# Moving the copy of the transposed probabilities from VectorE to ScalarE, and the next row maximum behind the softmax division

### What does this kernel compute?

```python
xn = layernorm(x)                                    # 8192 rows of 4096
y  = conv1d(xn, conv_w) + conv_b                     # 3 taps, 4096 -> 3072
q, k, v = split(y, 3)                                # blocks of 128 rows
qh, kh, vh = q@wq + bq, k@wk + bk, v@wv + bv         # 16 heads of 64
p  = softmax(causal(qh*scale @ kh.T))                # per block and head, 128x128
o  = ((p @ vh) @ wo + bo) @ proj_w + proj_b
w  = softmax(xn @ router_weight.T + router_bias); top 8 of 64 kept
g  = silu(xn * sum(w) + w @ expert_bias)
x  = x + o * g
```

### What does the change do?

The copy of `pPT` is an activation with the function Copy on ScalarE in place of a tensor copy on VectorE. In the loop it stands ahead of the exponential of the same pass, in the same block of ScalarE code. On VectorE, the row maximum of quad Q now stands behind the sums and multiplications of quad Q-1, instead of ahead of them. Behind the loop the last two copies are on ScalarE too, each in a block of its own.

```diff
@@ st_pte
-                cPTe.add(e.tensor_copy(pTs[:, sB:sB + 512], p_pT[:, sB:sB + 512]), 1)
+                cPTe.add(e.activation(pTs[:, sB:sB + 512], p_pT[:, sB:sB + 512],
+                                      AF.Copy), 1)
@@ the loop over Q
                     @DV
                     def _(e, Q=Q, Qs=Qs):
-                        st_dve1(e, Q)
                         if Q - 1 in Qs:
                             st_dve2(e, Q - 1)
+                        st_dve1(e, Q)
+
+                    @AC
+                    def _(e, Q=Q, Qs=Qs):
                         if Q - 2 in Qs:
                             st_pte(e, Q - 2)
-
-                    @AC
-                    def _(e, Q=Q, Qs=Qs):
                         st_exp(e, Q)
@@ behind the loop
                 @DV
                 def _(e, Qm=Qm):
                     st_dve2(e, Qm)
+
+                @AC
+                def _(e, Qm=Qm):
                     st_pte(e, Qm - 1)
...
-                @DV
+                @AC
                 def _(e, Qm=Qm):
                     st_pte(e, Qm)
```

### Where does the old version spend its time?

How to read it: one execution, slowest core, us unless ns; L and a number is a source line. 1 busy time by engine, 2 the same in 40 slices (tenths; PEclk the granted TensorE clock), 3 DMA queues, 4 the chain that set the end, 5 groups by cost and what they waited for, 6 DMA issues and landing times.

```text
span 1901.0 us, 17733 instructions; the slowest of 8 cores (1881.4 to 1901.0 us)
## 1 busy us (share of the span) xinstructions
PE 1527.7 (80%) x7424; PEld 723.6 (38%) x7424; DVE 474.4 (25%) x772; ACT 261.2 (14%) x293; POOL 185.4 (10%) x165
## 2 busy tenths in 40 slices
PE   0334499999999999999999999988376475698883
PEld 0234344444444444444444444433244243222221
DVE  2887500000000000000000000000724525177886
ACT  1000000000000000000000000097322322111211
POOL 0000011111111111111111111000000000012212
PEclk9866799999999999999999999999555555598786
DMA  5898566556666556666655666653000004905445
GB/s 138 189 209 189 81 78 76 74 74 76 78 78 77 73 74 75 78 78 77 76 73 75 78 78 77 82 84 45 1 0 1 1 0 73 204 1 177 145 121 177
DMA packets 230708, 163.61 MB, mean 86 GB/s; under 512 B 74579, under 2 KB 222291, under 8 KB 226387
## 3 DMA queue, kind: packets, MB, share of 16 engines
q0 software_dynamic: 155360, 92.97, 37.9%
q1 hardware_dynamic: 75270, 69.50, 14.2%
HBM read 220.69 MB, written 16.78 MB: 125 GB/s over the span
## 4 chain that ended last, share of the span: by engine, by line
PE 67%; DVE 16%; DMA 6%; ACT 5%; issue 4%; another core or an unknown queue 1%; DVEq 0%; SPq 0%; POOLq 0%; ACTq 0%
PE pCv L608 53%; PE pWO L885 6%; DMA AL<-x 5%; PE pPr L939 3%; DVE tStat L311 2%; ACT AL L670 2%; DVE AL L763 2%; DVE AL L385 1%; DVE AL L988 1%; PE pQ L692 1%; DVE tRs L755 1%; DVE AL L993 1%; DVE AL L368 1%; DVE AL L389 1%; ACT L670 1%
## 5 line engine op out<-in xcount | busy, mean ns | idle before, releaser
L608 PE MATMUL pCv<-AL 128*128 128x512 bf16 x4608 | 1000.6, 379 | 1.0 <-DVE tWmT L529 1.0
L608 PEld LDWEIGHTS pCv<-AL 128*128 128x128 bf16 x4608 | 449.4, 98 | 552.0 <-issue 1.3
L741 DVE TENSOR_REDUCE tSc<-pS 128x1 f32<-128x512 f32 x32 | 22.1, 691 | 1223.7 <-PE pS L734 1223.7
L554 POOL DMA_DIRECT2D AL<-cw x144 | 125.9, 875 | 1074.0 <-PE pCv L608 860.5
L433 PE MATMUL pLgT<-AL 128*64 128x128 bf16 x768 | 60.9, 259 | 148.8 <-DMA AL<-AL 148.8
L939 PE MATMUL pPr<-AL 128*128 128x512 bf16 x512 | 143.8, 431 | 43.4 <-DVE AL L988 25.2
L623 ACT ACTIVATE AL<-pCv,tCbT 128x512 bf16<-128x512 f32 x48 | 29.1, 688 | 889.2 <-PE pCv L608 889.2
L433 PEld LDWEIGHTS pLgT<-AL 128*64 128x64 bf16 x768 | 59.8, 139 | 149.7 <-issue 149.7
L885 PE MATMUL pWO<-AL 64*128 64x256 bf16 x512 | 109.8, 414 | 6.0 <-DVE AL L814 6.0
L775 PE MATMUL pPT<-tI,AL 128*128 128x128 bf16 x128 | 18.7, 299 | 107.4 <-DVE AL L763 107.4
L939 PEld LDWEIGHTS pPr<-AL 128*128 128x128 bf16 x512 | 49.2, 106 | 131.9 <-issue 95.9
(11 more groups left out here) (83 smaller groups left out, 709.9 us busy)
## 6 DMA issues: line engine op xcount, KB each, us to landing
AL<-cw POOLq DMA_DIRECT2D x144, 512.0 KB, 7.1
AL<-x SPq DMA_DIRECT2D x16, 2048.0 KB, 16.0
out<-AL SPq DMA_DIRECT2D x8, 2048.0 KB, 9.6
AL<-pw POOLq DMA_DIRECT2D x1, 8192.0 KB, 56.3
AL<-wq POOLq DMA_DIRECT2D x1, 2048.0 KB, 20.9
AL<-wk POOLq DMA_DIRECT2D x1, 2048.0 KB, 17.7
AL<-wv POOLq DMA_DIRECT2D x1, 2048.0 KB, 17.8
AL<-wo POOLq DMA_DIRECT2D x1, 2048.0 KB, 18.4
```

Of the source, the lines that this page charges most:

```text
L554: sCWs[gi % 4].add(e.dma_start(out=cwr[:, gi % 4, :].rearrange("p (g f) -> p g f", g=8), in_=d_cw[s, g].rearrange("g p f -> p g f")), 16)
L608: ins = e.matmul(p_cv[:, 512 * (bs + 2 * sub + hf): 512 * (bs + 2 * sub + hf) + 512], lhsT, xnTh[:, o:o + 512], start=(step == 0), stop=(s ...
```

### How long did it take before?

| what | before |
|---|---|
| time, median of 2 | 1902.14 us (1897.47 to 1906.8) |
| time of the profiled execution | 1902.86 us |
| its span, slowest core | 1901.0 us |
| TensorE matmul busy | 1527.7 us (80%) |
| VectorE busy | 474.4 us (25%) |
| ScalarE busy | 261.2 us (14%) |
| copy of `pPT` (L785), 32 times | 21.8 us, 680 ns each |
| activation table loads before the exponential (L748), 32 times | 41.1 us, 1283 ns each |
| output product `pWO` (L885), 512 matmuls | 109.8 us |
| granted TensorE clock, 1380 to 1605 us | 0.50 of full speed |

### What happened to the run time?

Faster: a run takes 1.7% less time than it did.

The median time of the changed kernel is 1870.8 us, that of the kernel before 1902.4 us. One execution of the changed kernel ran in a slower state of the chip (1930.8 us, one group of cores at a lower clock), so the two kernels are compared by their fast executions alone: ratio 0.9825, 95% interval 0.9806 to 0.9845. That is 33 us less (1902.4 x 0.0175), with an interval from 29 to 37 us.

A forecast was written before the change was run, and what follows sets the result against it. A round trip between VectorE and TensorE was taken to pace attention at 5.58 us a pass; once broken, VectorE bounds it. Net some 8.4 us a group, times four 34 us, gave 1868 us, 8 in 10 between 1853 and 1896.

The forecast's parts named there:

- The copy on VectorE lay in idle time, so taking it off gives nothing by itself: Attention pass: copy and 1.11 us of bias additions lie in TensorE's time, 1.08 us idle left; moving the copy alone gains nothing.
- The order breaks the trip maximum, multiplications, transpose, value matmuls, scores: Attention pass of 5.58 us: with the maximum behind the multiplications, TensorE's work for next scores runs beside exponential and sums.
- The load moves ahead of the Copy and serves both functions: ScalarE block of Copy and exponential: the 1.28 us table load moves into idle time and serves both.
- VectorE then bounds a pass at about 3.9 us: Attention pass once trip and load are out of the way: 2.87 less overlap plus 1.11, about 3.9 us.
- The sum of a group of eight quads: Per group: five passes save 8.5 us, last quad 2.7, first two passes lose 2.8; net some 8.4, times four 34.
- The last copy of a group has its load on the path, about 1.2 us, against a shorter queue of bias additions: End of each group: the last copy gets a load on the path, about 1.2 us, set against fewer queued additions.
- Denser work might raise TensorE's clock in the output product: Output product: a possible extra gain if TensorE's clock rose from 0.5; no size given.
- the case that the exponential keeps a load of its own: Attention pass: about 5.0 us if the load stays at the exponential; whole gain only 7 us, 1895 us.
- the same case might come out slower: Own exponential load, copy's load delaying value matmuls, one more load per group's tail: about 1908 us; slower had chance 0.02.

### Why was the prediction right?

It said 1868 us; the kernel takes 1870.8 us. **The main cause of the gain of 33 us:** attention was paced by a round trip between engines and not by any engine's work. The new order on VectorE breaks that trip, and the table load of 1.28 us, which then would be the next link, is moved ahead of the wait for the row maximum because Copy and exponential share a block of ScalarE code. A pass (one row maximum to the next) fell from 5.58 to 3.80 us. With the whole change but the two activations in separate blocks, so that the load stays behind the maximum, a pass took 5.01 us and the ratio was 0.9964 in place of 0.9825.

Step by step:

- *The copy on VectorE lay in idle time, so taking it off gives nothing by itself.* Right. With the copy and the load moved but the old order kept, the ratio was 0.9987 (0.9971 to 1.0003) and a pass took 5.53 us. A small part was missed, some 0.05 us a pass: the value matmuls then started 0.51 us behind the transposes in place of 0.60 us. That they had waited for the end of the copy is likely, not shown.
- *The order breaks the trip maximum, multiplications, transpose, value matmuls, scores.* Right. In the changed kernel the mask matmul, the last of TensorE's work for the next scores, ends 1.2 us before the next maximum starts. The order alone made a pass 5.01 us and the kernel 9 us faster; the load then stood in the chain.
- *The load moves ahead of the Copy and serves both functions.* Right: 8 loads at the exponential in place of 32. That its place counts, and not the number of loads, is shown by two kernels with the new order and the copy on VectorE, both with 32 loads: a pass took 5.01 us with the load behind the maximum and 4.40 us with it ahead. This was the least sure step, since no block of the kernel before mixed two functions. The Trainium skill ("ScalarE activation tables: per-element evaluation and per-set limits", section "Table sets in the compiler and the runtime") says that the loads are placed per block, by the longest run. This case's traces agree: one load in the mixed block, and one more per pass (64 in attention against 40) as soon as it is split.
- *VectorE then bounds a pass at about 3.9 us.* Right; it is 3.80 us, and the sums start with no idle time. The order and the early load with the copy still on VectorE gave 4.40 us: the copy's own 0.60 us counts only at this stage, and is worth 11 us of the 33 (ratio 0.9883 against 0.9825).
- *The sum of a group of eight quads.* Predicted: five passes save 8.5, the end 2.7, the start costs 2.8, net 8.4 us. Measured in the second group: from the third to the eighth maximum 8.95 us saved (27.89 against 18.94), from the eighth maximum to the output product 2.64 us saved (11.62 against 8.98), at the start 2.83 us lost; net 8.76 us. The passes came out a little better than forecast, 1.79 us each in place of 1.7. Times four that is 35 us, and 33 us were timed, with an interval of 29 to 37.
- *The last copy of a group has its load on the path, about 1.2 us, against a shorter queue of bias additions.* Right, and the sum put the two at nothing together: TensorE waited 1.71 us for the copy and its load, but the queue of bias additions that had held the last value matmuls before was gone, so they start only 0.24 us later after their transposes (2.86 against 2.62 us). The 2.64 us saved at the end are 2.79 saved up to the last transposes, 0.24 lost here and 0.09 saved behind.
- *Denser work might raise TensorE's clock in the output product.* It did not. Windows of the changed kernel (start and end; busy us and count on PE, PEld, DVE, ACT, POOL; granted clock; DMA share; GB/s), one in the passes and one in the product:

```profile
1400.00:1437.00 37.00, 16.28 (x96) 8.67 (x95) 27.95 (x87) 22.90 (x26) 0.00 (x0) 0.50 0.00 1
1438.00:1465.00 27.00, 27.00 (x129) 18.13 (x128) 0.00 (x0) 4.61 (x8) 0.00 (x0) 0.50 0.00 1
```

TensorE stayed at 0.50 of full speed (1.2 of 2.4 GHz), also where it was busy for all 27 us.

The prediction also named a gain of only 7 us for the case that the exponential keeps a load of its own. The kernel with the split blocks is that case, and it gained 7 us (2 to 11 by its interval): the price of this alternative was right too. That the same case might come out slower, at about 1908 us, did not show.

### What carries over to other kernels?

In a loop interleaved by hand over several engines, draw the trip that ends at the instruction with idle time in front of it, and ask which instruction in it stands there only because of its engine's listed order. Here moving that one came first: without it, the copy and the load moved gained nothing clear of noise; it alone gained 9 us, with the load moved as well 22 us, and with the copy off VectorE too 33 us. Taking work off an engine paid here only once that engine bounded the pass. Look for table loads behind a wait: an early activation of a function that shares the table, in the same block of code, takes the load ahead of the wait, even one of a single element.

### What was not expected of the hardware?

An activation of one element per partition took 0.20 us and its load 1.28 us, and together, ahead of the wait for the maximum, they shortened a pass from 5.01 to 4.40 us: 1.48 us of added or moved work in idle time of ScalarE. In the kernel with the new order alone, two passes of the profiled execution were 0.35 us longer than their neighbours (5.36 against 5.01 us): the multiplications started 0.53 us after the reciprocal in place of 0.18 us. The cause stays open.
